# Second FFN of a macaron block: an up-projection ahead of the output projection, its product in a wait of VectorE, and dummy matmuls ahead of the last down-projections

## The edit

PE computes chunk 3 of a of tile 0 ahead of the transpose of the heads of tile 1, then chunks 0 and 1 of b and the spread of the scales ahead of the output projection of tile 1, and chunks 2 and 3 of b behind it. The first half of b moves from bank 6 to bank 3, whose next writer, a of tile 1, now waits for the product ab that reads it. DVE makes ab of tile 0 before and right after the residual and statistics of tile 1; the second half of ab of tile 1 goes ahead of u; and the one half of ww that DVE makes goes behind hT of tile 0. POOL makes ww of tile 0 before the gate weights of tile 1. ACT copies a of tile 0 ahead of the heads of tile 1. PE runs five dummy matmuls of 512 columns into bank 0 between the last spread of the scales and the two down-projections.

```diff
--- before.py
+++ after.py
@@ -54,7 +54,7 @@
 CEILING = 3.0e38
 BIG = -1.0e38
 EPS = 1e-5
-IDLE_START, IDLE_LOAD = 9, 3
+IDLE_START, IDLE_LOAD, IDLE_END = 9, 3, 5
 
 
 class Shared:
@@ -330,7 +330,7 @@
     j.q_ps = [bank[i][:, 0:P] for i in (4, 5)]
     j.k_ps = [bank[i][:, 0:P] for i in (0, 1, 7)]
     j.v_ps = [bank[5][:, 0:6 * BLOCK], bank[7][:, P:P + 4 * BLOCK]]
-    m.idle_ps = [bank[7], bank[3], bank[2]]
+    m.idle_ps = [bank[7], bank[3], bank[2], bank[0]]
 
     a.score = [bank[0], bank[1], bank[2], bank[3]]
     a.pT_ps = [bank[4][:, 0:3 * P], bank[5][:, 0:3 * P]]
@@ -345,7 +345,7 @@
     f2.xT_ps = [bank[i][:, 0:P] for i in (0, 4)]
     f2.logits = [bank[i][:, 0:E] for i in (1, 5)]
     f2.a = [[bank[2][:, LOWER], bank[2][:, UPPER]], [bank[3][:, LOWER], bank[2][:, UPPER]]]
-    f2.b = [[bank[6][:, LOWER], bank[6][:, UPPER]], [bank[7][:, LOWER], bank[1][:, UPPER]]]
+    f2.b = [[bank[3][:, LOWER], bank[6][:, UPPER]], [bank[7][:, LOWER], bank[1][:, UPPER]]]
     f2.a_whole = bank[2]
     f2.scT = [bank[i][:, 0:P] for i in (0, 4)]
     f2.scT_again = [bank[i][:, 0:P] for i in (1, 5)]
@@ -482,10 +482,10 @@
 
     rstd(n3, 0)
     gate_weights(f2, 0)
+    weighted_half(f2, 0, 0)
     rstd(n3, 1)
+    weighted_half(f2, 0, 1)
     gate_weights(f2, 1)
-    weighted_half(f2, 0, 0)
-    weighted_half(f2, 0, 1)
     weighted_half(f2, 1, 1)
 
 
@@ -777,26 +777,26 @@
     unit_outputs(2)
     best(f2, 0)
     unit_outputs(3)
+    outputs(2)
     gate_places(f2, 0)
-    outputs(2)
     outputs(3)
     gate_scales(f2, 0)
+    up_product_half(f2, 0, 0)
     added_x2(1)
     third_stats(1)
+    up_product_half(f2, 0, 1)
     gated_half(f2, 0, 0)
     best(f2, 1)
     gate_places(f2, 1)
     gated_half(f2, 0, 1)
-    up_product_half(f2, 0, 0)
+    up_product_half(f2, 1, 0)
     gate_scales(f2, 1)
-    up_product_half(f2, 0, 1)
-    up_product_half(f2, 1, 0)
+    up_product_half(f2, 1, 1)
     gated_half(f2, 1, 0)
     gated_half(f2, 1, 1)
-    up_product_half(f2, 1, 1)
-    weighted_half(f2, 1, 0)
     turned_half(f2, 0, 0)
     turned_half(f2, 0, 1)
+    weighted_half(f2, 1, 0)
     turned_half(f2, 1, 0)
     turned_half(f2, 1, 1)
     residual(f2, m.x2, m.x3, 0)
@@ -933,8 +933,8 @@
     turned(f2, 0)
     pair_transposed(15)
     exponentials(n3, f2, 0)
+    up_kept_whole(f2, 0)
     heads_transposed(1)
-    up_kept_whole(f2, 0)
     scales_squared(f2, 0)
     turned(f2, 1)
     exponentials(n3, f2, 1)
@@ -1222,18 +1222,17 @@
     gate(f2, 0)
     values(7)
     outputs_transposed(2)
-    up_turned(f2, 0, f2.a, m.w1c, 0)
+    up_turned(f2, 0, f2.a, m.w1c, 0, 1, 2)
     outputs_transposed(3)
-    up_turned(f2, 0, f2.a, m.w1c, 1, 2)
+    up_turned(f2, 0, f2.a, m.w1c, 3).then_inc(f2.s_a, 2)
     heads_transpose(1)
-    up_turned(f2, 0, f2.a, m.w1c, 3).then_inc(f2.s_a, 2)
+    up_turned(f2, 0, f2.b, m.w3c, 0, 1).then_inc(f2.s_b, 1)
+    scales_spread(f2, 0)
     project(1)
-    scales_spread(f2, 0)
+    up_turned(f2, 0, f2.b, m.w3c, 2, 3).then_inc(f2.s_b, 1)
     turn(f2, 1)
-    pe.wait_ge(a.s_ot, 3)
-    up_turned(f2, 0, f2.b, m.w3c, 0, 1)
     gate(f2, 1)
-    up_turned(f2, 0, f2.b, m.w3c, 2, 3).then_inc(f2.s_b, 2)
+    pe.wait_ge(f2.s_ab, 1)
     up_turned(f2, 1, f2.a, m.w1c, 0, 1).then_inc(f2.s_a, 1)
     pe.wait_ge(f2.s_a_sb, 2)
     up_turned(f2, 1, f2.a, m.w1c, 2, 3).then_inc(f2.s_a, 1)
@@ -1241,6 +1240,7 @@
     pe.wait_ge(f2.s_sqT, 1)
     up_turned(f2, 1, f2.b, m.w3c, 2, 3).then_inc(f2.s_b, 1)
     scales_spread(f2, 1)
+    idle(IDLE_END, 3)
     down_turned(f2, 0)
     down_turned(f2, 1)
```

## What the kernel has to compute

```python
def ffn(xn):                                   # mixture of 8 experts, top 2
    scores = softmax(xn @ gate_w)              # gate_w 128 x 8
    scale = top-2 scores in their places, 0 elsewhere        # T x 8
    xs = scale.T[:, :, None] * xn[None]
    h = silu(xs @ w1) * (xs @ w3)              # per expert 128 -> 64
    return sum over experts of (h @ w2)        # 64 -> 128

x = L0_attn_x                                  # 1 x 2048 x 128, float32
x = x + 0.5 * ffn(layernorm(x))
x = x + attention(layernorm(x))                # 16 heads of 8, |i - j| <= 64, output projection
x = x + 0.5 * ffn(layernorm(x))
```

## Where the time went without the edit

| | |
|---|---|
| time, median of 3 runs | 63.72 us (63.66 to 63.98) |
| profiled execution: its own time; span of its slowest core | 63.4 us; 61.6 us (core 2) |
| spans of cores 0 to 7 | 58.9, 58.5, 61.6, 58.6, 58.5, 60.4, 58.5, 58.5 us |
| mean granted TensorE clock of cores 0 to 7 | 0.966, 1.000, 0.945, 1.000, 1.000, 0.943, 1.000, 1.000 |
| core 2, busy: PE, DVE, ACT, POOL | 51.5 (84%), 42.0 (68%), 31.0 (50%), 17.0 (28%) us |
| core 2, PEclk in 40 slices | `9999985599999999999999999999999999998559` |
| core 2, the 12 dummy matmuls of 512 columns (L986) | 4.8 us busy |

### Its profile

One profiled execution on the slowest core, in us unless ns is written; L12 is line 12 of the kernel. 1 busy time (PEld: TensorE's weight loads), 2 busy tenths in 40 slices (PEclk: granted clock), 3 DMA queues, 4 the chain that ended last, 5 costly groups with the idle time before them and its releaser, 6 DMA issues.

```text
span 61.6 us, 1711 instructions; the slowest of 8 cores (58.5 to 61.6 us)
## 1 busy us (share of the span) xinstructions
PE 51.5 (84%) x632; PEld 34.7 (56%) x632; DVE 42.0 (68%) x181; ACT 31.0 (50%) x89; POOL 17.0 (28%) x34
## 2 busy tenths in 40 slices
PE   4997199999899978998999999899996899506950
PEld 1334154442867755694576755776674589306930
DVE  0070785599779872589996949979785389999110
ACT  0083051351245667977997949989620537540000
POOL 5704031798237407100800000000032034561000
PEclk9999985599999999999999999999999999998559
DMA  0699741000000000000000000000000000000011
GB/s 0 141 153 259 198 115 59 0 0 0 0 0 5 0 0 0 11 5 0 0 11 0 0 0 11 0 0 0 11 0 0 11 0 5 0 0 0 0 43 43
DMA packets 1880, 1.66 MB, mean 27 GB/s; under 512 B 336, under 2 KB 1616, under 8 KB 1872
## 3 DMA queue, kind: packets, MB, share of 16 engines
q10 hardware_dynamic: 720, 0.60, 5.4%
q1 hardware_dynamic: 1152, 0.95, 5.3%
HBM read 1.42 MB, written 0.13 MB: 25 GB/s over the span
## 4 chain that ended last, share of the span: by engine, by line
PE 67%; DVE 12%; DMA 8%; issue 4%; ACT 4%; SPq 1%; DVEq 0%
PE psum L1075 8%; DMA x<-in_x 8%; PE psum L1061 6%; PE psum L960 6%; PE psum L1195 5%; PE psum L980 5%; PE psum L965 5%; PE psum L1106 4%; PE psum L1099 4%; PE psum L1182 4%; PE psum L1134 3%; PE psum L1026 2%; PE psum L974 2%; PE psum L1121 2%; DVE a_sc L669 2%
## 5 line engine op out<-in xcount | busy, mean ns | idle before, releaser
L879 ACT ACTIVATE a_pr<-a_sc,a_mx 128x192 f32<-128x192 f32 x32 | 12.7, 446 | 2.3 <-DVE a_mx L669 2.1
L669 DVE CUSTOM_DVE_ANT_0 a_sc<-psum,bands 128x192 f32<-128x192 f32 x32 | 9.5, 353 | 2.9 <-PE psum L1061 2.6
L407 POOL TENSOR_TENSOR n_rstd<-n_ve,mhalf 128x1 f32<-128x1 f32 x6 | 3.3, 546 | 26.9 <-DVE n_ve L502 26.9
L1075 PE MATMUL psum<-ident,a_pr 128*128 128x128 f32 x48 | 7.2, 280 | 0.4 <-ACT a_pr L879 0.3
L1075 PEld LDWEIGHTS psum<-ident,a_pr 128*128 128x128 f32 x48 | 5.2, 140 | 2.0 <-ACT a_pr L879 1.5
L494 DVE BATCH_NORM_STATS2 n_bnst<-x 128x6 f32<-128x128 f32 x8 | 2.2, 291 | 5.4 <-DMA x<-in_x 5.2
L1061 PE MATMUL psum<-k,qm 32*64 32x192 f32 x128 | 5.3, 346 | 0.3 <-issue 0.3
L986 PE MATMUL psum<-const-bfloat16-1.0 128*128 128x512 bf16 x12 | 4.8, 567 | 0.8 <-PEq L1301 0.8
L1195 PE MATMUL psum<-w,f_hT 128*128 128x128 f32 x16 | 3.3, 388 | 2.5 <-DVE f_hT L754 2.5
L676 DVE COPY a_pT<-psum 128x384 f32<-128x384 f32 x8 | 4.4, 552 | 0.7 <-PE psum L1075 0.7
L416 POOL TENSOR_TENSOR f_uu<-f_u,f_sc 128x512 f32<-128x512 f32 x3 | 3.8, 1280 | 2.8 <-DVE f_u L559 2.8
(11 more groups left out here) (107 smaller groups left out, 102.0 us busy)
## 6 DMA issues: line engine op xcount, KB each, us to landing
w<-in_w ACTq DMA_DIRECT2D x1, 259.5 KB, 5.9
w<-in_w ACTq DMA_DIRECT2D x2, 128.0 KB, 4.1
w<-in_w SPq DMA_DIRECT2D x2, 128.0 KB, 5.4
w<-in_w SPq DMA_DIRECT2D x1, 256.0 KB, 7.0
x<-in_x SPq DMA_DIRECT2D x1, 128.0 KB, 2.4
out<-x SPq DMA_DIRECT2D x2, 64.0 KB, 1.6
bands<-in_bands SPq DMA_DIRECT2D x1, 96.0 KB, 7.0
x<-in_x SPq DMA_DIRECT2D x1, 64.0 KB, 5.1
```

The source lines that it names most:

```text
L669: nc.vector.tensor_tensor_reduce(out=a.sc[:, pair, at], in0=a.score[i][:, 0:KEYS], in1=m.bands[:, head // H, :], scale=-HD ** -0.5, scalar ...
L879: nc.scalar.activation(a.pr[:, pair, e * KEYS:(e + 1) * KEYS], a.sc[:, pair, e * KEYS:(e + 1) * KEYS], ACT.Exp, bias=a.mx[:, head:head + 1 ...
L1075: last = nc.tensor.transpose(a.pT_ps[pair % 2][:, n * P:(n + 1) * P], a.pr[:, pair, n * P:(n + 1) * P], m.ident)
```

## Expected

The prediction took VectorE to bound the kernel where the change acts, from the residual of tile 1 to the first hT. Its sum was 63.72 - 0.95 (order) - 1.05 (clock) = 61.7 us, range 60.9 to 62.8.

## Measured

Faster: a run takes 3.4% less time than it did.

The changed kernel took 61.80 us (median of 4 runs, 61.35 to 61.88); the kernel before, timed again beside it, 63.85 us. The ratio is 0.966, 95% interval 0.954 to 0.977: faster by 3.4%. The forecast was 61.7 us, between 60.9 and 62.8. In some executions cores of one die or both ran at a mean clock of about 0.85 and the kernel took longer: one of four without the dummies (64.54 us), two of four with the dummies alone (64.18 and 64.23), one of two with the product behind the statistics (63.72), all three with GpSimd's order put back, whose profile is therefore read on the other die, and five of the seven of the kernel before beside these runs (64.47 to 65.34).

The account below looks back on a forecast made before the run.

Parts of the forecast that it names:

- The clock: Down-projections on the slowest core: five dummies fill most of TensorE's 2.51 us idle stretch and keep its clock up, 1.05 us gained.
- the feared delay of 0.5 us: Ahead of the down-projections: dummies at a halved clock run into them by 0.5 us and save no fall.
- The order: VectorE's list before the first hT gets shorter: 1.3 us gained, 0.35 given back, about 0.95 us net at full clock.
- three gains: Three things leave VectorE's list before the first hT: 0.41, 0.57 and about 0.35 us, 1.3 us together.
- a loss of 0.35: Given back before the first hT: VectorE's wait for ScalarE's copy, some 0.25 us, and GpSimd's ww of tile 1.
- One half of ab: Ahead of the residual of tile 1: this product fits VectorE's 0.91 us idle time, 0.41 us gained.
- The scales of tile 1: On VectorE: they took 0.92 us while GpSimd made ww; with ww of tile 0 made earlier, 0.57 us should go.
- The step that failed: VectorE's half of ww moves behind hT of tile 0, whose halves keep TensorE fed meanwhile: about 0.35 us gained.
- a wait for ScalarE's copy of a: On VectorE in tile 1: it may now wait for this copy, some 0.25 us lost.
- GpSimd's last ww: GpSimd's ww of tile 1 will still hold up the first hT, counted within the 0.35 us given back.
- The rival: GpSimd's ww of tile 0 stretches VectorE's instructions during tile 1's statistics (two times 0.57); with late dummies 64.0 us, chance slower 0.03.

## Review

### Why the prediction was right

**The main causes.** Two gains make the 2 us. The new order shortens the stretch from the residual of tile 0 after the attention to the last residual from 15.40 to 14.56 us at full clock, 0.84 us; and the five dummy matmuls keep TensorE at its full clock in the down-projections, where the fall cost the slowest core of the profile before 16.62 - 15.40 = 1.22 us. In the profile after, all eight cores have 14.55 to 14.58 us. The profiled span went only from 61.6 to 60.0 us, as 2.07 us less in this stretch and 0.51 us more ahead of it, in the early stages; in both executions the slowest core was one whose clock also fell at around 9 to 12 us, which the change doesn't touch. That the whole time came within 0.1 us of the 61.7 forecast is in part luck, for the early stages alone differ between cores by more than 2 us.

**The clock was forecast as 1.05 us, and its mechanism is shown.** TensorE was idle for 2.51 us ahead of the down-projections, and on three of eight cores their clock went to half (1.2 instead of 2.4 GHz). With the new order but without the dummies the idle stretch was 1.54 us, and five of eight cores still fell, with 15.24 to 15.69 us instead of 14.56. With the dummies alone in the old order, none of eight fell and all had 15.38 to 15.39 us. Over all profiles, 9 of 24 cores fell without the dummies and none of 36 with them (the cores of one die of one run left out). The page "TensorE: Matmul & The Clock Gate" of the Trainium skill, section "What's actually happening", says that the clock follows how busy TensorE has lately been. By that rule dummies in the stretch help, and 9 of 24 against none of 36 agrees. The dummies ran in 1.25 us and ended before hT was ready, so the feared delay of 0.5 us didn't come.

**The order was forecast as 0.95 us net and gave 0.84, but one of its steps missed.** It stood on three gains, 1.3 us together, and a loss of 0.35:

- One half of ab = a * b was to be made in the 0.91 us that VectorE waited ahead of the residual of tile 1, for 0.41 us. It fits the wait as forecast: VectorE idled 0.91 us ahead of this residual before, and 0.48 us, ahead of the product, after. Putting this one product back behind the statistics cost 0.57 us: about 0.2 us of it where the product then stands, and the rest, about 0.4, through a chain that the prediction didn't see. GpSimd, given its input later, began its first ww of tile 0 so late that it held up the rstd of tile 1 (the reciprocal root of the layernorm) behind it, ScalarE waited for that rstd, and VectorE waited 0.47 us for ScalarE.
- The scales of tile 1 were to lose 0.57 us, since GpSimd no longer multiplies beside them. That is what happened: they went from 0.92 to 0.35 us. Moving only one product behind the scales in the old kernel also brings them to 0.35 us, but that kernel gained 0.35 us, because VectorE then waited 0.26 us for GpSimd's gate weights. And it is VectorE's order that does it, by making ab of tile 0 early. Putting back GpSimd's order alone in the new kernel cost 0.08 us. The page "SBUF — State Buffer" of the Trainium skill, section "Who interferes with whom", says that a VectorE instruction with both inputs in SBUF contends with a GpSimd instruction that reads SBUF, and that one with at most one SBUF input outside the two-port modes doesn't. The rows agree: while GpSimd made ww, the scales (two inputs in SBUF) grew by 0.57 us, and the statistics of tile 1 (one input) stayed at 0.29 us.
- **The step that failed:** VectorE's half of ww behind hT of tile 0, "whose halves keep TensorE fed meanwhile", was put at 0.35 us. It is worth 0.03. With the half put back ahead, the first down-projection started 0.34 us later, but the sixteen matmuls then took 2.02 us instead of 2.33. TensorE isn't fed meanwhile: tile 0's half of the matmuls takes about 1.0 us (an estimate, half of 2.02), so from 54.63 to about 55.64 us, while VectorE makes the half of ww from 54.75 us and has the first hT of tile 1 ready at 55.26 + 0.42 = 55.68 us at the earliest.
- The loss was put at 0.35 us, 0.25 of it a wait for ScalarE's copy of a and the rest GpSimd's last ww, which holds up the first hT. The first part came, smaller: where nothing holds VectorE up, such an instruction starts 0.33 to 0.34 us behind the one before it, and the first product of tile 1 started 51.71 - 51.20 = 0.51 us behind u, so about 0.17 us was lost to the copy. The prediction had no term for a second wait, for TensorE's spread of the scales: u of tile 1 started 53.09 - 52.51 = 0.58 us behind the product, about 0.24 us lost. The second part of the forecast loss was a gain. GpSimd's last ww no longer waits for the last ab of VectorE's list, and the first matmul came 54.63 - 53.76 = 0.87 us behind the start of the first hT, where it was 54.21 - 53.12 = 1.09: 0.22 us gained.

So the net is near the forecast partly by luck. With the half of ww put back, the rest of the new order still gave 15.40 - 14.58 = 0.82 us, where the forecast without that half was 1.33 - 0.35 - 0.35 = 0.63. The rows on core 4 at full clock add up as follows, from the residual of tile 1 to the first hT: 0.57 us less for the scales, 0.33 less for the product, 0.33 less for the half of ww, 0.17 and 0.24 more for the two waits, 0.82 of the 0.85 us measured (47.25 to 53.12, then 48.74 to 53.76). Then come 0.22 us less up to the first matmul, 0.31 more in the down-projections, and 0.08 less ahead of it all, as the residual of tile 1 comes 6.30 us after that of tile 0 instead of 6.38. Read so, 0.85 + 0.22 - 0.31 + 0.08 = 0.84 us. This is a reading of two timelines, not a run for each term: the two waits, the 0.22 and the 0.08 us weren't measured alone.

One pattern in the rows bears on the next change. GpSimd's last ww ended at 53.78 us before and at 54.21 after, and the first matmul of the down-projections followed 0.43 and 0.42 us behind it. With GpSimd's order put back, with the product behind the statistics and with one product moved in the old kernel it followed 0.42 to 0.43 us behind as well; with VectorE's half of ww ahead of hT it didn't. So VectorE's list is not all that counts ahead of the first matmul: in the new kernel this ww waits for ScalarE's squares of the scales of tile 1. No run shortened that path, so what it is worth isn't shown.

**The rival didn't come.** GpSimd's ww of tile 0 beside the statistics of tile 1 was to stretch VectorE's instructions as it had stretched the scales. It ran beside them from 48.88 to 49.61 us, and the statistics took 0.29 us as before.

### What to carry to other kernels

Price a move by the stretch that it lies in and by the next wait behind it: an instruction taken from ahead of the first matmul is worth little if the last matmul waits for the same engine (0.03 us here). Where an instruction with both inputs in SBUF is slow on VectorE, look at what GpSimd does at that moment, and at which of VectorE's results let GpSimd begin. In a kernel on many cores compare a fixed stretch on every core, not the spans: here it was the same within 0.03 us on cores of one clock, while the whole times of the kernel before went from 63.66 to 64.68 us.

### What the runs showed of the hardware

A shorter idle stretch didn't mean fewer falls of the clock: 5 of 8 cores fell after 1.54 us, 3 of 8 after 2.51 us, and 1 of 8 after 2.63 us in the kernel with one product moved. The same stretch with the same work gave both outcomes on cores of one run. Nor did the clock always fall behind the stretch: on core 5 of the kernel before it was at half from about 0.8 us ahead of the first matmul, on core 2 from about 0.5 us behind it. The samples are small, so only this is shown: about 1.25 us of dummy matmuls in the stretch ended the falls.

A granted clock of 1.000 doesn't say that the early matmuls ran fast. Timelines of the changed kernel, core 1 and then core 4, both with a mean clock of 1.000:

```profile
6.54 0.82 PE L986 MATMUL psum<-const-bfloat16-1.0 128*128 128x512 bf16 x3
...
7.19 1.88 PE L960 MATMUL psum<-w,f_xnT 128*128 128x512 f32 x4
```

```profile
7.13 1.49 PE L986 MATMUL psum<-const-bfloat16-1.0 128*128 128x512 bf16 x3
...
8.41 2.46 PE L960 MATMUL psum<-w,f_xnT 128*128 128x512 f32 x4
```

Three dummies took 1.49 instead of 0.82 us, and core 4 reached the residual of tile 0 at 42.44 us, core 1 at 40.64. Why these matmuls were slow under a recorded full clock stays open. It is now the early stages that choose the slowest core: the starts of the tail (from the residual of tile 0 after the attention to the last residual) spread over 2.54 us (40.64 to 43.18), the tails over 0.03 us.
